# Softmax maxima sent straight from SBUF into the query stack, rotated sums on POOL, and new places for the last stages

### Which function is being tuned?

```python
x = L0_attn_q                                   # (8, 512, 128) float32
xn = _layernorm(x)
s = _L0_attn_ref(xn, ...)                       # 16 heads of width 8: softmax(Q K^T / sqrt(8)) V, then W_out
g = _silu(_L0_ffn_ref(xn, ...))                 # two loops of: rmsnorm, 4 groups x 2 experts (top 2, top 1), z += mixed
x = x + s * g
xn = _layernorm(x)
s = _L1_attn_ref(xn, ...)                       # below
g = _silu(_L1_ffn_ref(xn, ...))                 # 8 experts, top 2 by sigmoid, relu squared
x = x + s * g

def _L1_attn_ref(x, ...):
    magnitude = sigmoid(x @ W_mag.T + b_mag) * 5.0
    mem_r = cumsum(magnitude * x * cos_phi);  mem_i = cumsum(magnitude * x * sin_phi)
    inv_sqrt = 1.0 / sqrt(cumsum(magnitude) + 1e-08)
    mr, mi = mem_r * inv_sqrt, mem_i * inv_sqrt
    retrieved_r = mr * cq + mi * sq;  retrieved_i = mi * cq - mr * sq
    context = concatenate([x * cos_phi, x * sin_phi, retrieved_r, retrieved_i])
    h = gelu(layernorm(context) @ W1.T + b1)
    return x + h @ W2.T + b2
```

### What does the change do?

The maxima no longer go through DRAM: for each half, four transfers copy eight rows each of the transposed maxima from SBUF into the spare rows of the query stack, and the scores wait for two of them at a time. The maxima are stored in an order that fits this, and are negated and split in two VectorE operations instead of three. The sums of the rotated memory parts (`rot_b`) go from VectorE to POOL. The order tables are changed from the start on, most of all after step `s.24`.

```diff
-        mneg = sb("mneg", [P, NT, H])
-        scr_m = nc.dram_tensor("scr_m", [HALVES, PIECES * H, HS], F32).ap()
-        m_out = (sem("m_out_0"), sem("m_out_1"))
-        shifted = (sem("shifted_0"), sem("shifted_1"))
+        shifted = tuple(tuple(sem(f"shifted_{h}_{k}") for k in range(HJ // 2)) for h in range(HALVES))
...
                 e.wait_ge(w.mpt_ok, h + 1)
-                e.dma_start(scr_m[h], mpt[:, h, :].bitcast(F32)).then_inc(m_out[h], 16)
-                e.wait_ge(m_out[h], 16)
-                src = scr_m[h].rearrange("(p g j) n -> p g j n", p=PIECES, g=RG)
-                for p in range(PIECES):
-                    e.dma_start(q_st[SPARE + 4 * p:P:32, :, span(h)].bitcast(F32), src[p]).then_inc(shifted[h], 16)
+                for j in range(HJ):
+                    e.dma_start(q_st[SPARE:P:32 // PIECES, j, span(h)].bitcast(F32),
+                                mpt[RG * PIECES * j:RG * PIECES * (j + 1), h, :].bitcast(F32)).then_inc(shifted[h][j // 2], 16)
...
-                    if q == 0 and kt == 0:
-                        e.wait_ge(shifted[h], 16 * PIECES)
+                    if q < 2 and kt == 0:
+                        e.wait_ge(shifted[h][q], 16 * 2)
...
(POOL)
+                if kind == "rot_b":
+                    hs = span(h)
+                    e.wait_ge(w.turned, h + 1)
+                    e.wait_ge(w.rot_in, 2 * h + 2)
+                    e.tensor_tensor(mem_r[:, hs], wc[:, hs], turns[:, hs], ALU.add)
+                    e.tensor_tensor(mem_i[:, hs], wgt[:, hs], ws[:, hs], ALU.subtract).then_inc(w.mem_in, 1)
...
(VectorE)
-                    at_ = 2 * HJ * a + j
-                    e.tensor_reduce(smax[:, t, at_:at_ + HJ + 1:HJ], pair_of("unit", n), AX.X, ALU.max
+                    at_ = RG * j + 2 * a
+                    e.tensor_reduce(smax[:, t, at_:at_ + 2], pair_of("unit", n), AX.X, ALU.max
...
-                    link(ts(mneg[:, tspan(h), :], smax[:, tspan(h), :], -1.0, None, ALU.mult))
-                    link(e.tensor_copy(m2[:, :, 0:H], mneg[:, tspan(h), :]))
-                    tt(m2[:, :, H:2 * H], mneg[:, tspan(h), :], m2[:, :, 0:H].bitcast(F32), ALU.subtract
-                       ).then_inc(w.mp_ok, 1)
+                    link(ts(m2[:, :, 0], m1, -1.0, None, ALU.mult))
+                    stt(m2[:, :, 1], m1, -1.0, m2[:, :, 0].bitcast(F32), ALU.mult, ALU.subtract).then_inc(w.mp_ok, 1)
...
-                    link(tt(wgt[:, hs], scan[:, 1, hs], cq[:, hs], ALU.mult))
-                if kind == "rot_b":
-                    e.wait_ge(w.rot_in, 2 * h + 2)
-                    tt(mem_r[:, hs], wc[:, hs], turns[:, hs], ALU.add)
-                    link(tt(mem_i[:, hs], wgt[:, hs], ws[:, hs], ALU.subtract))
+                    tt(wgt[:, hs], scan[:, 1, hs], cq[:, hs], ALU.mult).then_inc(w.turned, 1)
                 if kind == "mem":
+                    e.wait_ge(w.mem_in, h + 1)
...
 PE_ORDER, from s.24 on (before, then after)
-    ... q.0@5 s.31@3 pv.28@7 pv.29 pv.30
-    pv.31 att.1@5 f.0.0@6 f.0.1@1 f.0.2@3 warm.6@5 tick.4@4 y2.0.0@0 yT.1@3 f.0.3@2 mag.1@1 lg1.1@3 q.1@2 y2.0.1@4
-    y2.0.2@1 f.1.0@5 hida.0@3 f.1.1@2 hidb.0 f.1.2@0 st.0@7 hida.1@5 f.1.3@0 y2.0.3@7 y2.1.0@2 y2.1.1@4 y2.1.2@3
-    hidb.1 st.1@4 gT.0@2 mlpa.0@7 mlp.0 y2.1.3@3 gT.1@5 mlpa.1@6 mlp.1 warm.7@3 tick.5@7
+    ... s.31@3 pv.28@7 pv.29 pv.30
+    pv.31 f.0.0@2 att.1@1 f.0.1@0 y2.0.0@5 f.0.2@1 warm.6@2 f.0.3@6 yT.1@7 y2.0.1@4 lg1.1@7 q.1@3 f.1.0@6 mag.1@2
+    y2.0.2@5 f.1.1@6 hida.0@2 f.1.2@0 hidb.0 f.1.3@6 y2.0.3@1 st.0@4 y2.1.0@0 tick.4@7 y2.1.1@4 hida.1@6 hidb.1 st.1@4
+    y2.1.2@2 y2.1.3@5 gT.0@3 mlpa.0@4 mlpa.1@2 gT.1@3 mlp.0 mlp.1 tick.5@3 warm.7@5
 DVE_ORDER, the end (before, then after)
-    norm.7 cw2.0 x1.1 scan.0 yn.1 rot_a.0 recip.0 sg.1 split.1 phase.1 rot_b.0 mem.0 residue.1 wc.1 scan.1 rank.1
-    acc.1 cw2.1 var.0 rot_a.1 rot_b.1 ga.0 recip.1 mem.1 last.0.2 last.0.3 var.1 last.1.2 ga.1 mix.0 last.1.3 out.0
-    mix.1 out.1
+    norm.6 o.7 norm.7 scan.0 x1.1 rot_a.0 yn.1 split.1 recip.0 sg.1 phase.1 acc.1 residue.1 wc.1 mem.0 scan.1 rank.1
+    cw2.1 var.0 rot_a.1 recip.1 mem.1 last.0.2 ga.0 last.0.3 var.1 last.1.2 ga.1 last.1.3 mix.0 mix.1 out.0 out.1
 POOL_ORDER, the end (before, then after)
-    fold.0 add.1.3 fold.1 add.1.4 add.1.5 add.1.6 add.1.7 scale.0 c0.0 c1.0 sigmoid.0 scale.1 c0.1 c1.1 rot.0
-    sigmoid.1 rot.1 var.0 sum.0.0 sum.0.1 sum.1.0 sum.1.1 var.1
+    fold.0 add.1.3 fold.1 add.1.4 add.1.5 add.1.6 add.1.7 scale.0 c0.0 c1.0 sigmoid.0 scale.1 sum.0.0 rot.0 c0.1
+    rot_b.0 c1.1 sigmoid.1 rot.1 sum.0.1 rot_b.1 var.0 sum.1.0 sum.1.1 var.1
```

More of the change, by code:

```diff
@@ L77 @@
 PE_ORDER = """
-    warm.0@4 warm.1@7 warm.2@4 tick.0@7 xs.0.0@7 tick.1@4 xs.0.1@0 warm.3@3 warm.4@5 tick.2@5 lg.0@7 zT@2 u.0.0@5
-    u.0.1@3 qk.0@6 u.0.2@2 qk.1@4 u.0.3@1 u.0.4@0 u.0.5@5 y.0.0@7 y.0.1@6 unit.0@3 unit.1@0 u.0.6@5 u.0.7@2 u.0.8@7
-    unit.2@3 unit.3@5 unit.4@1 y.0.2@0 u.0.9@3 u.0.10@4 unit.5@5 unit.6@1 u.0.11@3 y.0.3@7 unit.7@2 unit.8@5 y.0.4@4
+    warm.0@4 warm.1@0 warm.2@4 tick.0@2 xs.0.0@7 xs.0.1@0 tick.1@1 warm.3@3 warm.4@5 tick.2@5 lg.0@5 zT@0 u.0.0@5
+    u.0.1@3 u.0.2@2 qk.0@6 qk.1@7 u.0.3@1 u.0.4@0 u.0.5@5 y.0.0@7 y.0.1@6 unit.0@3 unit.1@0 u.0.6@2 u.0.7@5 u.0.8@7
@@ L81 @@
+    unit.2@3 unit.3@5 unit.4@1 y.0.2@0 u.0.9@3 u.0.10@4 unit.5@6 unit.6@1 u.0.11@3 y.0.3@7 unit.7@2 unit.8@5 y.0.4@4
     u.0.12@3 u.0.13@2 unit.9@5 unit.10@0 u.0.14@7 y.0.5@3 u.0.15@4 unit.11@5 unit.12@0 xs.1.0@2 y.0.6@7 lg.1@3 y.0.7@4
     u.1.0@0 u.1.1@3 unit.13@5 unit.14@1 u.1.2@7 u.1.3@4 y.1.0@0 unit.15@1 unit.16@5 u.1.4@7 u.1.5@4 u.1.6@2 u.1.7@1
-    v@7 xs.1.1@3 y.1.1@4 unit.17@1 unit.18@5 y.1.2@3 mpt.0@4 lg.2@7 u.1.8@2 u.1.9@6 y.1.3@0 y.1.4@1 unit.19@3 tick.3@5
+    v@7 xs.1.1@3 y.1.1@4 unit.17@1 unit.18@5 y.1.2@3 mpt.0@0 lg.2@7 u.1.8@2 u.1.9@6 y.1.3@5 y.1.4@1 unit.19@3 tick.3@2
@@ L84 @@
     u.1.10@6 u.1.11@7 unit.20@3 unit.21@0 u.1.12@6 u.1.13@5 u.1.14@2 unit.22@6 unit.23@4 s.0@0 y.1.5@3 warm.5@2
     unit.24@6 s.1@4 s.2@1 pv.0@0 unit.25@6 unit.26@3 pv.1 u.1.15@1 rows@2 unit.27@3 s.3@6 y.1.6@5 s.4@3 unit.28@1 pv.2
-    pv.3 s.5@6 unit.29@1 s.6@3 y.1.7@0 s.7@1 unit.30@3 s.8@5 pv.4@7 pv.5 pv.6 unit.31@3 s.9@0 pv.7 s.10@5 s.11@2
+    pv.3 s.5@6 s.6@3 unit.29@1 y.1.7@0 s.7@1 s.8@5 unit.30@3 pv.4@7 pv.5 pv.6 unit.31@3 s.9@0 pv.7 s.10@5 s.11@2
     s.12@0 mpt.1@4 pv.8@7 pv.9 s.13@3 s.14@5 pv.10 pv.11 cols@1 s.15@3 pv.12@0 pv.13 pv.14 pv.15 s.16@2 s.17@4 s.18@6
-    att.0@0 s.19@4 s.20@1 s.21@6 pv.16@3 pv.17 pv.18 pv.19 s.22@4 s.23@0 yT.0@7 pv.20@3 lg1.0@5 mag.0@4 s.24@6 s.25@0
@@ L89 @@
-    pv.21 pv.22 s.26@4 s.27@6 pv.23 pv.24@2 s.28@0 s.29@3 pv.25 pv.26 pv.27 s.30@0 q.0@5 s.31@3 pv.28@7 pv.29 pv.30
-    pv.31 att.1@5 f.0.0@6 f.0.1@1 f.0.2@3 warm.6@5 tick.4@4 y2.0.0@0 yT.1@3 f.0.3@2 mag.1@1 lg1.1@3 q.1@2 y2.0.1@4
-    y2.0.2@1 f.1.0@5 hida.0@3 f.1.1@2 hidb.0 f.1.2@0 st.0@7 hida.1@5 f.1.3@0 y2.0.3@7 y2.1.0@2 y2.1.1@4 y2.1.2@3
-    hidb.1 st.1@4 gT.0@2 mlpa.0@7 mlp.0 y2.1.3@3 gT.1@5 mlpa.1@6 mlp.1 warm.7@3 tick.5@7
+    att.0@0 s.19@4 s.20@1 s.21@6 pv.16@3 pv.17 pv.18 pv.19 s.22@4 s.23@0 yT.0@6 pv.20@3 lg1.0@5 mag.0@4 q.0@2 s.24@6
@@ L93 @@
+    s.25@4 pv.21 pv.22 s.26@1 pv.23 s.27@6 pv.24@5 s.28@2 pv.25 s.29@6 s.30@0 pv.26 pv.27 s.31@3 pv.28@7 pv.29 pv.30
+    pv.31 f.0.0@2 att.1@1 f.0.1@0 y2.0.0@5 f.0.2@1 warm.6@2 f.0.3@6 yT.1@7 y2.0.1@4 lg1.1@7 q.1@3 f.1.0@6 mag.1@2
+    y2.0.2@5 f.1.1@6 hida.0@2 f.1.2@0 hidb.0 f.1.3@6 y2.0.3@1 st.0@4 y2.1.0@0 tick.4@7 y2.1.1@4 hida.1@6 hidb.1 st.1@4
+    y2.1.2@2 y2.1.3@5 gT.0@3 mlpa.0@4 mlpa.1@2 gT.1@3 mlp.0 mlp.1 tick.5@3 warm.7@5
 """
@@ L96 @@
     xT.0.0 w1hi.0 xT.0.1 w1hi.1 nT w1hi.2 tanh.0 silu.0.0 cut.0 cut.1 silu.0.1 silu.0.2 silu.0.3 silu.0.4 wy.0.0
[L97 to L105, removed]
+    silu.0.5 wy.0.1 silu.0.6 silu.0.7 silu.0.8 silu.0.9 silu.0.10 silu.0.11 wy.0.2 v_hi wy.0.3 silu.0.12 wy.0.4
@@ new lines @@
+    silu.0.13 silu.0.14 zs.0 wy.0.5 silu.0.15 xT.1.0 sin wy.0.6 silu.1.0 wy.0.7 tanh.1 silu.1.1 silu.1.2 silu.1.3
+    silu.1.4 silu.1.5 silu.1.6 zs.1 silu.1.7 xT.1.1 wy.1.0 wy.1.1 wy.1.2 tanh.2 silu.1.8 silu.1.9 wy.1.3 wy.1.4
+    silu.1.10 silu.1.11 silu.1.12 silu.1.13 silu.1.14 exp.0 wy.1.5 exp.1 exp.2 silu.1.15 rows gate.0 exp.3 exp.4
+    wy.1.6 exp.5 exp.6 wy.1.7 exp.7 exp.8 exp.9 exp.10 exp.11 gate.1 exp.12 exp.13 exp.14 exp.15 exp.16 exp.17 exp.18
+    exp.19 exp.20 exp.21 exp.22 yT.0 exp.23 tg.0 exp.24 exp.25 exp.26 exp.27 exp.28 exp.29 exp.30 exp.31 sqrt.0
@@ L106 @@
+    relu.0.0 square.0.0 turns.0 relu.0.1 part.0.0 square.0.1 yT.1 relu.0.2 relu.0.3 square.0.2 square.0.3 relu.1.0
+    tg.1 part.0.1 squares.0 relu.1.1 relu.1.2 turns.1 square.1.0 sqrt.1 square.1.1 relu.1.3 part.1.0 square.1.2
+    part.1.1 square.1.3 squares.1 gelu.0 mix.0 gT.0 gelu.1 mix.1 gT.1
 """
 DVE_ORDER = """
-    zs0.0 zs0.1 split0.0.0 w1lo.0 z0 w1lo.1 route_a.0 split0.0.1 w1lo.2 cut.0 cut.1 route_b.0 max.0 max.1 max.2 max.3
+    zs0.0 zs0.1 split0.0.0 w1lo.0 z0 split0.0.1 w1lo.1 route_a.0 w1lo.2 cut.0 cut.1 route_b.0 max.0 max.1 max.2 max.3
@@ L110 @@
```

(25 more changed lines are left out.)

### Where does the old version spend its time?

How to read it: one execution, slowest core, us unless ns; L and a number is a source line. 1 busy time by engine, 2 the same in 40 slices (tenths; PEclk the granted TensorE clock), 3 DMA queues, 4 the chain that set the end, 5 groups by cost and what they waited for, 6 DMA issues and landing times.

```text
span 151.2 us, 3396 instructions; the slowest of 8 cores (147.9 to 151.2 us)
## 1 busy us (share of the span) xinstructions
PE 142.8 (94%) x1222; PEld 116.6 (77%) x1222; DVE 113.7 (75%) x306; ACT 110.5 (73%) x222; POOL 78.9 (52%) x100
## 2 busy tenths in 40 slices
PE   6799979999999999999999999698999999999993
PEld 4488877898998998979666855374556989998882
DVE  2579757875798689978686676743788899999983
ACT  3157638274998396657989999299999979698650
POOL 8800999524699427999980520003900359357600
PEclk9999999999999999999999999999999999999999
DMA  5995133878000000000000000000000000000002
GB/s 93 117 357 213 42 83 88 224 263 275 9 0 0 4 0 2 5 9 7 0 0 4 0 0 13 11 2 4 0 4 0 0 0 4 0 0 2 4 0 69
DMA packets 3954, 7.22 MB, mean 48 GB/s; under 512 B 609, under 2 KB 2146, under 8 KB 3810
## 3 DMA queue, kind: packets, MB, share of 16 engines
q1 hardware_dynamic: 3522, 6.75, 16.0%
q10 hardware_dynamic: 416, 0.26, 0.6%
HBM read 5.11 MB, written 0.33 MB: 36 GB/s over the span
## 4 chain that ended last, share of the span: by engine, by line
PE 71%; ACT 7%; DMA 6%; DVE 4%; POOL 4%; issue 3%; SPq 2%; DVEq 0%; ACTq 0%; POOLq 0%
PE ps L506 15%; PE ps L572 6%; PE ps L483 6%; ACT probs L749 5%; PE ps L636 5%; PE ps L522 5%; PE ps L484 4%; PE ps L487 4%; PE ps L619 4%; PE ps L563 3%; PE ps L389 2%; DMA qk_st<-squares 2%; DMA scr_m<-mpt 2%; DMA qk_st<-scr_m 2%; PE ps L494 2%
## 5 line engine op out<-in xcount | busy, mean ns | idle before, releaser
L1035 DVE TENSOR_REDUCE smax<-ps 128x2 f32<-128x1024 f32 x32 | 38.3, 1222 | 15.3 <-PE ps L522 15.3
L749 ACT ACTIVATE probs<-ps 128x1024 f32<-128x1024 f32 x32 | 30.9, 1036 | 3.3 <-PE ps L563 3.0
L506 PE MATMUL ps<-w_sb,hid 128*128 128x128 f32 x256 | 31.6, 278 | 0.0
L506 PEld LDWEIGHTS ps<-w_sb,hid 128*128 128x128 f32 x256 | 29.7, 192 | 1.1 <-issue 0.7
L709 ACT ACTIVATE hid<-ps 128x512 f32<-128x512 f32 x32 | 18.7, 604 | 10.4 <-PE ps L487 9.6
L720 ACT ACTIVATE part_y<-ps,cw 128x128 f32<-128x128 f32 x64 | 18.2, 376 | 7.1 <-PE ps L506 4.2
L483 PE MATMUL ps<-x_hi,w_hi 128*128 128x256 f32 x64 | 20.1, 315 | 0.0
L878 POOL TENSOR_TENSOR z<-z,part_y 128x256 f32<-128x256 f32 x16 | 11.7, 732 | 14.3 <-ACT part_y L720 10.3
L484 PE MATMUL ps<-x_hi,w_lo 128*128 128x256 f32 x64 | 17.9, 279 | 0.0
L487 PE MATMUL ps<-x_lo,w_hi 128*128 128x256 f32 x64 | 17.9, 279 | 0.0
L572 PE MATMUL ps<-probs,v_aug 128*32 128x256 f32 x256 | 16.7, 384 | 0.0
(11 more groups left out here) (224 smaller groups left out, 296.7 us busy)
## 6 DMA issues: line engine op xcount, KB each, us to landing
c_second<-in_second SPq DMA_DIRECT2D x1, 1028.0 KB
w_sb<-in_w SPq DMA_DIRECT2D x1, 768.0 KB, 10.2
probs<-in_w SPq DMA_DIRECT2D x1, 512.0 KB, 8.8
qk_st<-scan SPq DMA_DIRECT2D x4, 128.0 KB, 3.0
qk_st<-scan SPq DMA_DIRECT2D x8, 64.0 KB, 2.4
qk_st<-squares SPq DMA_DIRECT2D x8, 64.0 KB, 2.7
probs<-in_v SPq DMA_DIRECT2D x1, 512.0 KB, 4.6
v_sb<-in_v SPq DMA_DIRECT2D x1, 512.0 KB, 6.7
```

What stands on the lines that cost most here:

```text
L506: i = e.matmul(bank[:, at_:at_ + P], slot[:, m * HS + t * P:m * HS + (t + 1) * P], w2_sb[:, 2 * (c % E0) + m, :], start=m == 0, stop=m == 1)
L749: a(probs[:, v % PROBS].rearrange("p (u c) n -> p u (c n)", u=2), pair_of("s", v), ACT.Exp, scale=float(HD) ** -0.5).then_inc(w.p_ok, 1)
L1035: e.tensor_reduce(smax[:, t, at_:at_ + HJ + 1:HJ], pair_of("unit", n), AX.X, ALU.max).then_inc(w.max_ok, 1)
```

### What were the times without the change?

| | us |
|---|---|
| median of 3 runs | 152.47 (152.12 to 153.68) |
| profiled execution, its own time | 152.99 |
| its span, slowest of 8 cores | 151.2 (147.9 to 151.2) |
| busy: TensorE (PE) | 142.8 (94%) |
| busy: VectorE (DVE) | 113.7 (75%) |
| busy: ScalarE (ACT) | 110.5 (73%) |
| busy: GpSimd (POOL) | 78.9 (52%) |

### What was predicted before the run?

The prediction took TensorE to bound the kernel where the change acts. Its sum was 152.5 - 1.4 (wait for the maxima) - 0.2 (small gaps) = 150.9 us, with 149.7 to 152.3 us in 8 of 10 cases.

### Faster or slower?

Change in run time: +2.3%.

| | before | changed |
|---|---|---|
| median, us | 152.31 (152.12 to 153.68, 4 runs) | 156.17 (155.71 to 156.66, 4 runs) |
| profiled execution, its own time | 152.99 | 155.71 |
| its span, slowest of 8 cores | 151.2 | 153.9 (150.6 to 153.9) |
| busy: PE / DVE / ACT / POOL | 142.8 / 113.7 / 110.5 / 78.9 | 145.8 / 114.5 / 109.1 / 81.7 |

The ratio is 1.0234, 95% interval 1.0164 to 1.0305: the change costs 3.9 us by the medians (2.7 between the two profiled executions). It was forecast to save 1.6.

What follows compares the result with a forecast made beforehand.

Steps and rivals of the forecast that it cites:

- The new order can regain at most small TensorE gaps: Around the transposes: TensorE gaps of 0.48 and 0.28 us could shrink; a third was counted, 0.2 us gained.
- The direct transfers: Before the second half's first score step: one DRAM hop less removes TensorE's 1.37 us wait for the maxima, 1.4 us gained.
- The strongest way to a slower kernel: Second half's hidden product, one output product earlier, waits 3 us on POOL: 153.9 us; chance 0.10 of slower by over 1%.
- the sums on POOL: Chain to the memory's product: 0.73 us per 128x256 operation on POOL, 0.7 us more a half than on VectorE.

### Why was the prediction wrong?

It said 150.9 us (149.7 to 152.3) and faster; the kernel takes 156.17 us in place of 152.31.

- **The main cause of the loss** is one word of ScalarE's table: the cast of the second layer's expert weights (`v_hi`) was moved ahead of the step that empties the PSUM bank of the fourth expert output (`wy.0.3`). In the profiled execution of the changed kernel ScalarE stood 2.5 to 4.4 us for the load of those weights, and on five cores TensorE then waited 0.27 to 1.50 us for the bank. Put into the old kernel alone, this move makes it 157.36 us against 152.70 (ratio 1.0299, interval 1.0108 to 1.0491); taken out of the changed kernel alone, it gives 154.59 us (ratio to the old kernel 1.0087 in place of 1.0234). The same stands in the middle core, the median span of all cores of the executions that the ratios use: 149.50 us before, 151.65 with the change, 151.55 with this word alone moved, and 150.40 with it alone put back. On core 3 of the changed kernel the step behind the cast had its input by 34.1 us and started at 38.64, behind the cast of 37.69. The Trainium skill, PSUM — Partial Sum Buffer, section Engine vs sequencer instructions, says that ScalarE's queue is strictly first in, first out; the trace agrees.
- **The step that failed:** "The new order can regain at most small TensorE gaps", of which 0.2 us was counted. It priced the new order by what it could win around the transposes of the last stages, and gave the changes at its front no price. The profile before had the price. These are rows of its slowest core: the queue of SyncE, the list of DMA issues (its last column is us from issue to landing), ScalarE's timeline, and TensorE's, with the product that takes the bank over (`u.0.14`).

```profile
32.53 0.58 SPq L368 DMA_DIRECT2D probs<-in_v  x1
...
probs<-in_v SPq DMA_DIRECT2D x1, 512.0 KB, 4.6
...
32.89 1.14 ACT L720 ACTIVATE part_y<-ps,cw 128x128 f32<-128x128 f32 x4 [0.15 <-PE ps L506]
...
38.11 1.08 ACT L725 CAST v_hi<-probs 128x1024 fp32r<-128x1024 f32 x1
...
37.16 0.39 PE L483 MATMUL ps<-x_hi,w_hi 128*128 128x256 f32 x1
```

  The load lands near 32.5 + 4.6 = 37.1 us. A cast of 1 us placed ahead of the part_y at 32.89 makes that step start near 38.1, 5 us late, and end near 39.2. TensorE wants its bank at 37.2 us there, so it must wait some 2 us; with only this word moved it waited 1.76 us on this core, and 3.16 on the worst.
- **Behind the longest wait the clock fell too.** On that worst core TensorE's granted clock was 0.57 and 0.58 for the 4 us behind the wait of 3.16 us, and the stretch with the wait in it took 9.1 us in place of 4.26, so some 1.7 us more than the wait. The slowest core sets the time, and this is one reason why the word costs the kernel more (4.6 us by the ratio) than the middle core (2.1).
- **Two smaller changes at the front** have no price in the prediction either. One of the products that give the maxima (`unit.5`) was moved to another pair of PSUM banks; the fourth expert output product then waits for VectorE's reduction, 0.41 or 0.42 us on every core of the changed kernel, and the wait is gone with the old banks. A filler product (`tick.1`) that stood between the first two pairs of transposes was moved behind both. With it put back alone the kernel takes 155.48 us in place of 156.17, and the intervals (1.0172 to 1.0215, 1.0164 to 1.0305) overlap, so that its share is not shown.
- **The late starts are not shown to come from the change.** In the profiled execution of the changed kernel TensorE had no wait behind the cast on the slowest core: its expert products began at 13.57 us at the lower clock. With only the cast put back, and TensorE's table still the changed one, they began at 10.7 to 12.4 us on the eight cores; with TensorE's first lines as before, one core still began at 13.5. So these runs do not tell how much of such a start the change brings.
- **The direct transfers** were judged rightly in kind: one hop less, the wait of 1.37 us gone. The term was 1.4 us. Alone in the old kernel they bring 0.9 us (151.98 against 152.85, ratio 0.9940): the slowest core gets the whole wait back, but the time is that of whichever core is then slowest, and the other seven had waited 0.5 us at most.
- **The term for small gaps of the last stages** (0.2 us gained) came out as a loss of the same size: from the first score step of the second half to the last product every core takes 49.85 us, where it took 49.67. The two gaps that it counted on, 0.48 and 0.28 us, are 0.48 and 0.40.
- **The strongest way to a slower kernel** was named as the hidden product waiting 3 us for the sums on POOL, 153.9 us in all. The direction came true and this way did not. The sums do take 1.4 us a half on POOL, about as costed, but TensorE waits for them on no core of the changed kernel, and with three places of the front undone and these sums left on POOL the kernel takes 153.16 us (ratio 1.0045, interval 0.9999 to 1.0091).
- **What stays open:** the direct transfers alone bring the ratio to 0.9940 and the last stages add 0.2 us, 0.001, so the kernel with three places of its front mended should stand at 0.995. It stood at 1.0045, about 1.4 us more. Little of that is in the middle core: it spans 149.65 us, against 149.20 with the direct transfers alone, and the last stages explain 0.2 of the difference. The rest is in late cores. In its profiled execution one core began its expert products at 13.3 us and spanned 152.4 us, where the other seven spanned at most 150.4. More than 1.5 us above the middle core stood 5 of its 72 cores, 6 of 144 in the old kernel, and none of 32 with the direct transfers alone. These counts are too small to tell whether the change makes late cores more frequent.

### What carries over to other kernels?

When a change re-lays the order of work of several engines, price every word that moved, also far from the part that the change is named after: for each, what its step waits for, when that lands by the trace, and which bank or buffer the steps behind it would free. A step that waits for a load is best placed behind the steps that free something, unless the load has landed by then; if it must stand early, the load's place in its queue has to move too. A wait taken off the slowest core is worth less than its length where the other cores hardly had it (0.9 us for 1.37 here), so look at all cores before a term is put at its full length. Where the slowest of eight cores sets the time, compare the middle core (the median span of all cores) too: it tells what a change costs every core, apart from what a late core adds.

### What did the runs show of the hardware?

- The clock of TensorE rises at different moments in cores that run the same program, and one late core sets the time. Of the eight cores of the old kernel some had the higher level at 6.5 us and others near 10; in the changed kernel two had it only at 15.1 and 16.3. From 8 to 14 us core 5 had 0.60 and then 0.50 of 2.4 GHz granted, after 2 us in which TensorE was busy for 0.82 us. In the old kernel core 5 was busy for 1.27 us of the same 2 us, and kept 1.00. The Trainium skill, TensorE: Matmul & The Clock Gate, section Part 1: The HAM clock gate, names two levels, 1.2 and 2.4 GHz, and says that the moment of the rise varies from run to run of one kernel; the steps of 0.21 and 0.12 us for 256 columns agree with the two values.
- The clock can fall again behind a wait in the middle of the kernel. With the cast alone moved, one core waited 3.16 us and then had 0.57 and 0.58 granted for 4 us; in the changed kernel with `tick.1` alone put back, one core waited 2.10 us and had 0.50 granted from 42 to 44 us. Each lost some 1.7 us beyond the wait. Other cores waited 1.76 to 2.23 us and kept 1.00.
- The granted clock in the records does not always show this. On core 6 of the changed kernel every window says 1.00, while 256 columns take 0.21 us up to 16.3 us; the spacing of equal products is the surer sign.
- A copy of eight rows of 1 KB from SBUF to SBUF costs about 0.6 us of the queue of SyncE (four in 2.38 us), where the old way had one issue of 0.33 us and two of 0.51 to 0.62 us.
